# New orders of loads, ring places and steps, breaks in GpSimd's splitting, and a token shift read from PSUM, in a five-layer kernel

### What is the reference?

```python
# x: (16, 64, 512), ctx_1024: (16, 1601, 512)
x = x + xattn(norm(x), ctx, mask)    # q = xn @ Wq (16 heads x 64); kv = norm(ctx) @ Wkv (one head);
                                     # softmax(q k^T, masked) v @ Wout
                                     #   + (silu(gate) * a) @ Wff2, with a, gate = split(xn @ Wff1)
x = x + attn0(norm(x))               # 16 heads x 32, causal, 64 keys
y = norm(x)                          # token shift:
y_prev = concat([0, y[:, :-1]], axis=1)
xk = mu_k * y + (1 - mu_k) * y_prev
xr = mu_r * y + (1 - mu_r) * y_prev
x = x + sigmoid(xr @ W_r.T) * (square(relu(xk @ W_k.T)) @ W_v.T)
x = x + window(norm(x), ctx, ids, pointers)   # 3 gathered context rows for each token
x = x + attn1(norm(x))               # 16 heads x 32, with biases
x = x + ffn(norm(x))                 # layernorm(gelu(y @ ternary(W_fc).T)) @ ternary(W_proj).T
# ternary(W) = sign(W) * min(round(abs(W) / mean(abs(W))), 1)
```

### What was edited?

The output blocks of the cross-attention (xo) are loaded ahead of the proj blocks. Ring places are no longer taken in turn, but by RELEASED, a list of the order in which the blocks are let go; the late place opens at mix r. At the start the context is loaded in front of the second query block, each partition reading neighbouring rows in one piece, and the second query product becomes a step of the path. In `steps_short` the gather's index work moves up among the scores, two ff2 products move in among the values, and only the first proj block is made ternary ahead of xo, two more in the stage of the first attention. GpSimd waits for its own result after the second of the four operations on a block and after the last. The token shift is written into PSUM with a zero column; ScalarE scales the shifted part out of PSUM by 1 - mu, VectorE multiplies the other by mu and adds. The bias row of v moves ahead of the scores. `fill` is called in several places of the later layers and returns at once; bank 6 of PSUM stays held.

```diff
@@ -66,7 +66,7 @@
 UNITS = [("q", i) for i in range(2)]
 UNITS += [(n, i) for i in range(4) for n in ("ffg", "ffa")]
 UNITS += [("fc", i) for i in range(4)] + [("ff2", i) for i in range(4)]
-UNITS += [("proj", i) for i in range(4)] + [("xo", i) for i in range(2)]
+UNITS += [("xo", i) for i in range(2)] + [("proj", i) for i in range(4)]
 UNITS += [("a0", n) for n in "qkvo"] + [("mix", n) for n in "krv"]
 UNITS += [("win", n) for n in ("qj", "kj", "qi", "ki", "vj", "vi", "out")]
 UNITS += [("a1", n) for n in "qkvo"]
@@ -82,25 +82,34 @@
 LOWS, CONTEXT_LOWS = 4, 1
 
 
-def places(units, few, more):
-
-
-
-
-    order, out, last = list(range(few)), {}, {}
+RELEASED = [("q", i) for i in range(2)] + ["context"] + [(n, i) for i in range(4) for n in ("ffg", "ffa")]
+RELEASED += [("ff2", i) for i in range(2)] + [("fc", i) for i in range(4)] + [("ff2", i) for i in range(2, 4)]
+RELEASED += [("xo", 0), ("proj", 0), ("xo", 1), ("proj", 1), ("a0", "q"), ("proj", 2), ("a0", "k"), ("a0", "v"), ("proj", 3), ("a0", "o")]
+RELEASED += [("mix", n) for n in "krv"] + [key for key in UNITS if key[0] in ("win", "a1")]
+
+
+def places(units, few, context, late=0, opened=None):
+
+
+
+
+    out, last, rank = {}, {}, {place: -1 for place in range(few)}
+    rank.update({few + i: RELEASED.index("context") for i in range(context)})
     for key in units:
-        order = [few + i for i in more.get(key, ())] + order
-        place = order.pop(0)
-        order.append(place)
+        if key == opened:
+            rank.update({few + context + i: -1 for i in range(late)})
+        place = min(rank, key=lambda x: (rank[x], x))
         before = last.get(place)
         out[key] = place, out[before][1] + 1 if before else 1, before
         last[place] = key
+        rank[place] = RELEASED.index(key)
     return out
 
 
-RING_PLACES = places(UNITS, RING, {("ffa", 3): (0, 1), ("mix", "k"): (2,)})
-LOW_PLACES = places(LOWERED, LOWS, {("ffa", 2): (0,)})
+RING_PLACES = places(UNITS, RING, CONTEXT_RING, LATE_RING, ("mix", "r"))
+LOW_PLACES = places(LOWERED, LOWS, CONTEXT_LOWS)
 Q_BANK = 1, 3
+FILL_BANK = 6
 
 
...
+    scores.insert(scores.index(("ffa", 1)) + 1, ("window",))
     scores.insert(scores.index(("ffg", 3)), SUMS[0][0])
-    low_hidden = [("hlow", i) for i in range(4)]
     gsum, gamma, thr, *tern = TERNARY_STEPS[0]
-    values = values[:2] + SUMS[0][3:] + [("shift", 1, 1)] + values[2:4] + low_hidden[:2] + values[4:6] + [gsum, gamma, thr]\
-        + values[6:8] + tern[:1] + low_hidden[2:] + values[8:12] + tern[1:2] + values[12:16] + tern[2:3] + [("window",)] + values[16:20] + tern[3:] + values[20:]
+    order = start + scores + [SUMS[0][1], ("table",)] + values[:2] + [("hlow", 0), SUMS[0][2], ("ff2", 0), ("shift", 1, 1)]
+    order += values[2:4] + [SUMS[0][3], ("hlow", 1)] + values[4:6] + [gsum, gamma, thr, ("ff2", 1)] + values[6:8] + tern[:1] + values[8:10] + tern[1:2]
+    order += values[10:12] + tern[2:3] + values[12:14] + tern[3:] + values[14:16] + [("hlow", 2)] + values[16:20] + [("hlow", 3)] + values[20:]
     gsum, gamma, thr, *tern = TERNARY_STEPS[1]
-    return (start + scores + SUMS[0][1:2] + [("table",)] + SUMS[0][2:3] + values + SUMS[1] + [("ff2", 0), ("olow", 0), ("ff2", 1), ("olow", 1), ("ff2", 2)]
-            + [gsum, ("ff2", 3), gamma, thr] + tern[:2] + [("sign", 1, 2), ("sign", 1, 3), ("xo", 0), ("xo", 1)])
+    return (order + SUMS[1] + [("ff2", 2), ("olow", 0), ("ff2", 3), ("olow", 1), ("xo", 0), gsum, gamma, thr] + tern[:1]
+            + [("sign", 1, i) for i in range(1, 4)] + [("xo", 1)])
 
 
...
         mix_low = [m.take((KC, P), BF16) for _ in range(2)]
         qjT, qiT = ([m.take((KC, P), BF16), mix_low[i]] for i in range(2))
-        moved = m.take((KC, NB, S + 1))
         step = m.take((KC, P))
         kact = step
+        prevs = step, junk
         kactT = [m.take((KC, P), BF16) for _ in range(2)]
-        recept = moved.rearrange("p k b s -> p (k b s)")[:, 0:D]
+        recept = m.take((D,))
         more_ring += [m.take((KC, D)) for _ in range(LATE_RING)]
         combT = [[x.rearrange("p k n -> p (k n)").bitcast(BF16)[:, i * KC * P:(i + 1) * KC * P].rearrange("p (k n) -> p k n", k=KC)
                   for i in range(2)] for x in (qf, kf)]
...
+        zero = column(4)
+        rest_mu = column(2 * KC)
         onehot = column(6)
...
-                return before.ready(key), before.at[key][1]
+                at = paths["short"] if key[1] else before
+                return at.ready(key), at.at[key][1]
             if key[0] in ("ffg", "ffa"):
...
 
             return 2 * LAYERS.index(name) + half
+
+        def shifted(bank):
+
+            return bank[:, 0:2 * NB * (S + 1)].rearrange("p (k b s) -> p k b s", k=2, b=NB)
 
         def high_part(x):
...
             pe.wait_ge(y_ready, 1)
             turned(psum[:, 0], ybuf).then_inc(before.ready("z"), 1)
-            def queries(i):
+            keep_busy(psum[:, 2], 10)
+            def queries(i, bk):
                 key = ("q", i)
-                before.open(pe, key, Q_BANK[i])
+                bk.open(pe, key, Q_BANK[i])
                 wait_loaded(pe, key)
                 pe.wait_ge(yf_ready, 1)
-                turned_direct(psum[:, Q_BANK[i]], key).then_inc(before.ready(key), 1)
-
-            queries(0)
+                turned_direct(psum[:, Q_BANK[i]], key).then_inc(bk.ready(key), 1)
+
+            queries(0, before)
 
             before.open(pe, "head", 4, False)
...
@@ -718,7 +735,11 @@
             nc.switch_bb("pe_tail")
 
 
-            held = set()
+            held = {FILL_BANK}
+
+            def fill(n):
+
+                return
 
             def take(key, high=True):
...
@@ -758,6 +779,7 @@
 
             def attention(name):
                 n = BLOCKS[name]
+                fill(30)
                 waits = turn_y(name)
...
@@ -765,7 +787,9 @@
                     turned_product(bank, (name, x), yT, waits).then_inc(banks.ready((name, x)), 1)
                     waits = waits[:2]
 
-
+                v_bank = take((name, "v"), False)
+                pe.wait_ge(rows_loaded, 16)
+                row(v_bank, 0, 2 * n + 1, True)
                 for r in range(4):
                     key = name, "s", r
...
@@ -783,9 +807,6 @@
                             ins = pe.matmul(bank[half, keys], qf[f, m, t], kf[f, m, t], start=n == 1,
                                             stop=n == 1 or m >= KC - 2 and b == NB - 1)
                     ins.then_inc(banks.ready(key), 1)
-                v_bank = take((name, "v"), False)
-                pe.wait_ge(rows_loaded, 16)
-                row(v_bank, 0, 2 * n + 1, True)
                 wait_loaded(pe, (name, "v"))
                 product(v_bank, (name, "v"), yT, waits, first=False).then_inc(banks.ready((name, "v")), 1)
 
...
@@ -827,11 +848,14 @@
             ins.then_inc(banks.ready("four"), 1)
 
             for half in range(2):
-                bank = take(("y", "mix", half), False)
+                bank = shifted(take(("y", "mix", half), False))
                 pe.wait_ge(y_ready, y_count("mix", half))
-                for k in (2 * half, 2 * half + 1):
-                    ins = pe.transpose(bank[:, k * P:(k + 1) * P], ybuf[:, k * P:(k + 1) * P], ident[:])
+                pe.matmul(bank[:, :, :, 0], ident[:], zero.rearrange("p (k b) -> p k b", k=2), start=True, stop=True)
+                for k in range(2):
+                    sl = slice((2 * half + k) * P, (2 * half + k + 1) * P)
+                    ins = pe.transpose(bank[:, k, :, 1:S + 1], ybuf[:, sl], ident[:])
                 ins.then_inc(banks.ready(("y", "mix", half)), 1)
+            fill(12)
...
                     act.dma_start(cN[natural][0:R, kt:kt + (1 if c == 0 else 4), :],
                                   a["ctx"][b * SCTX + s0 + 100 * kt:b * SCTX + s0 + 100 * kt + w]
-                                  .rearrange("(t r) d -> r t d", r=R)).then_inc(nat_in[natural], 16)
+                                  .rearrange("(r t) d -> r t d", r=R)).then_inc(nat_in[natural], 16)
 
 
             act.dma_start(cols[:], a["columns"]).then_inc(cols_loaded, 16)
+            act.dma_start(mask_head[:], a["mask_head"]).then_inc(mask_loaded, 16)
             act.dma_start(wkv[:], a["wkv"]).then_inc(wkv_loaded, 16)
-            act.dma_start(mask_head[:], a["mask_head"]).then_inc(mask_loaded, 16)
             act.dma_start(mask_cols[:], a["mask_cols"]).then_inc(mask_loaded, 16)
             act.dma_start(mrow[96:97, 0:NB, :], a["mask_rows"][:, TAIL, :].rearrange("(o b) n -> o b n", o=1)).then_inc(mrow_in, 16)
...
@@ -1103,14 +1132,17 @@
             attention("a0")
 
             keep_x(bank_of(("a0", "o")), "mix")
-            for half in range(2):
-                key = "y", "mix", half
-                banks.wait_ready(act, key)
-                for k in (2 * half, 2 * half + 1):
-                    ins = copy(moved[:, k, :, 1:S + 1], bank_of(key)[:, k * P:(k + 1) * P].rearrange("p (b s) -> p b s", b=NB))
```

(110 more changed lines are left out.)

4 lines of the change are left out of this document (1 added, 3 removed).

### What did one profiled run look like?

The page is one execution under the profiler, slowest core; times in us unless marked ns, Lnnn a source line. Parts: engine busy times, 40 slices in busy tenths (PEclk is TensorE's granted clock), DMA queues, the critical chain, the costliest instruction groups (busy, mean ns, idle before and its releaser), DMA issues.

```text
span 272.7 us, 4303 instructions; the slowest of 8 cores (267.7 to 272.7 us)
## 1 busy us (share of the span) xinstructions
PE 211.2 (77%) x1682; PEld 138.1 (51%) x1682; DVE 170.6 (63%) x304; ACT 86.3 (32%) x124; POOL 159.1 (58%) x171
## 2 busy tenths in 40 slices
PE   7399378989798899185689763697975849896895
PEld 5399277977344343023653411645644819643452
DVE  3343579755549999536549967846499354544694
ACT  2013002037759885752001204033011011033440
POOL 8810089996799700899999908489599091000000
PEclk9889869999659999959895979586896895989999
DMA  7999999999944705997813039999500000000001
GB/s 165 276 286 217 328 397 325 343 315 341 329 186 157 272 36 184 299 334 269 287 38 102 0 131 306 321 344 370 215 12 2 0 0 2 2 0 0 0 2 38
DMA packets 9345, 49.31 MB, mean 181 GB/s; under 512 B 1543, under 2 KB 2569, under 8 KB 3945
## 3 DMA queue, kind: packets, MB, share of 16 engines
q1 hardware_dynamic: 8212, 47.84, 53.1%
q0 software_dynamic: 240, 0.79, 1.0%
q10 hardware_dynamic: 870, 0.37, 0.6%
HBM read 48.73 MB, written 0.26 MB: 180 GB/s over the span
## 4 chain that ended last, share of the span: by engine, by line
PE 43%; DVE 31%; DMA 11%; issue 6%; SPq 2%; POOL 2%; ACT 2%; another core or an unknown queue 1%; DVEq 0%; POOLq 0%; ACTq 0%
PE psum L508 18%; DMA scratch<-in_ctx 9%; PE psum L523 8%; DVE ternary L1268 8%; PE psum L928 3%; POOL low L1726 2%; DMA ring<-in_weights 2%; PE psum L901 2%; PE psum L826 2%; DVE scratch L1527 2%; SPq L1679 1%; PE psum L653 1%; PE psum L531 1%; ACT scratch L936 1%; DVE scratch L1378 1%
## 5 line engine op out<-in xcount | busy, mean ns | idle before, releaser
L1726 POOL TENSOR_TENSOR low<-ring 128x512 bf16<-128x512 f32 x72 | 84.3, 1203 | 55.2 <-DMA ring<-in_weights 47.2
L1726 POOL TENSOR_TENSOR scratch<-ring 128x512 bf16<-128x512 f32 x24 | 28.0, 1195 | 7.3 <-PE psum L508 7.3
L1726 POOL TENSOR_TENSOR low<-scratch 128x512 bf16<-128x512 f32 x28 | 29.2, 1075 | 0.0
L508 PE MATMUL psum<-yT,ring 128*128 128x128 bf16 x320 | 23.4, 238 | 4.9 <-issue 4.7
L936 ACT ACTIVATE scratch<-psum 128x512 f32<-128x512 f32 (+5 forms) x27 | 12.9, 501 | 43.5 <-PE psum L485 14.5
L508 PEld LDWEIGHTS psum<-yT,ring 128*128 128x128 bf16 x320 | 21.8, 107 | 6.4 <-issue 5.5
L1268 DVE SCALAR_TENSOR_TENSOR ternary<-ring,small,ternary 128x2048 bf16<-128x2048 f32 x5 | 21.2, 4261 | 0.4 <-DVE oT L1384 0.2
L653 PE MATMUL psum<-scratch 100*128 100x512 f32 x32 | 19.9, 719 | 1.8 <-ACT scratch L1018 1.6
L508 PE MATMUL psum<-yT,low 128*128 128x128 bf16 x176 | 14.9, 250 | 2.8 <-issue 2.3
L531 PE MATMUL psum<-yTf,ring 128*128 128x128 f32 x96 | 12.9, 300 | 3.9 <-DVE yTf L1283 3.9
L508 PEld LDWEIGHTS psum<-yT,low 128*128 128x128 bf16 x176 | 13.2, 114 | 3.3 <-issue 2.5
(11 more groups left out here) (240 smaller groups left out, 438.6 us busy)
## 6 DMA issues: line engine op xcount, KB each, us to landing
ring<-in_weights SPq DMA_DIRECT2D x32, 1024.0 KB, 15.3
scratch<-in_weights SPq DMA_DIRECT2D x10, 1024.0 KB, 10.8
scratch<-in_tail_t SPq DMA_DIRECT2D x2, 800.0 KB, 15.8
scratch<-in_ctx SPq DMA_DIRECT2D x2, 800.0 KB
X<-in_x SPq DMA_DIRECT2D x1, 256.0 KB, 3.3
win<-in_wkv ACTq DMA_DIRECT2D x1, 256.0 KB, 8.4
tokens<-ybuf SPq DMA_DIRECT2D x1, 256.0 KB, 2.0
win<-in_ctx,row_of POOLq DMA_INDIRECT x3
```

The source lines that it names most:

```text
L508: ins = pe.matmul(bank[:, sl], w[:, k, sl], x[:, k, :], start=not begun, stop=at == 2 and half == 1 and m == KC - 1 and k == KC - 1 and pa ...
L1726: ins = pool.tensor_tensor(low_of(unit)[:, k], whole(unit)[:, k], high_of(unit)[:, k], ALU.subtract)
```

### How long did it take before?

| | us |
|---|---|
| median of 3 runs | 274.84 |
| lowest, highest | 273.84, 277.36 |
| the profiled execution's own time | 274.5 |
| its span on the slowest core | 272.7 |

### What was expected?

The prediction took a long chain of small stages, no engine full, as the bound and summed the waits touched: 5 + 2 + 4 + 1 + 1 - 1 = 12 us, from 274.8 to 263 us, range 255 to 271.

### What happened to the run time?

Faster: a run takes 4.5% less time than it did.

| | us |
|---|---|
| before, median | 274.67 |
| after, median of 4 | 262.53 (261.51 to 264.45) |
| ratio, 95% interval | 0.955 (0.946 to 0.964) |
| after: the profiled execution and its slowest core's span | 261.51, 259.7 |

The account below looks back on a forecast made before the run.

Parts of the forecast that it names:

- Output blocks loaded first: End of the context layer: loading the cross-attention's output blocks ahead of proj frees TensorE's wait; about 7 us possible, 5 taken.
- the index work and the bias rows: The gather's index work and the bias rows leave the chain in part: 1 us gained.
- Context's load in front: Kernel start: context loads 1 MB earlier, in longer pieces, give 3 us there; GpSimd keeps most, leaving 1.
- Ternary pass in the first attention: First attention: breaks in GpSimd's work shorten VectorE's 10.33 us pass, returning up to 3.5 us; net 2.
- The deduction of 1.5 us for two more passes: First attention: two more ternary passes than one, one between q and k, cut the gain from 3.5 us to 2.
- Token shift: Token-shift layer: the two subtractions, 2.06 and 2.10 us, leave the chain; 4 us gained.
- The other side: Later proj blocks and passes hold the ring, next layers load late, TensorE's clock falls: 278 us; slower given 0.05.
- Breaks cost GpSimd little: GpSimd's many short breaks, together with one PSUM bank less, may cost 1 us, a guess.
- The bank of PSUM kept back: One PSUM bank less, together with GpSimd's short breaks, may cost 1 us, a guess.

### Why was the prediction right, and which of its steps were not?

The forecast was 263 us and the measured time 262.53. The total was right in part by luck: it was reached by terms that were off in both directions.

- **Main cause.** Most of the gain comes from taking VectorE out of GpSimd's way, in two stages: 4.2 us in the first attention and 7.8 in the layer of the token shift, on the mean core. GpSimd's splitting (it works out the low part of each weight block) held up VectorE operations with both inputs in SBUF. Before, the ternary pass after the softmax of the first attention, 2.3 us by itself, waited for the end of GpSimd's run of work behind the gathers and took 6.9 to 14.1 us on the eight cores, and small 128x128 operations of the shift took about 1 us each in place of 0.25 to 0.3. Breaks in GpSimd's work (a wait after every second operation) cured the first: alone in the old kernel they brought the first attention from 36.0 to 32.2 us; they left the small operations slow. For those there were two cures, each enough: the shift read from PSUM (alone, 23.2 to 16.0 us in its layer), and the new order of loads, ring places and steps, which brings GpSimd's work ahead of the shift (alone, 23.2 to 16.6).
- **Parts depend on each other.** Breaks alone gave 2.5 us and the new order alone under 1, but the two together 264.0 us, nearly 11 less. Without breaks the new order gained 7.5 us on the mean core and lost it on the slowest, where a pass between q and k was held for 14 us. Whether a core's pass began 0.2 us behind the start of GpSimd's run of work or 0.9 us ahead of it made 14.0 us or 2.3. The metric takes the slowest of 8 cores, so such a wait on one core costs as much as one on all.
- **Output blocks loaded first, 5 us forecast: fell.** The forecast read, rightly, that TensorE waited for these two blocks at the end of the context layer, and took the wait for the last one and the place in the load queue for its cure. With the blocks put back behind the proj blocks the kernel took 262.8 us, the same, and TensorE did not wait for them even so: the rest of the new order had brought them 8 us forward. TensorE's last product of the layer came 6.9 us earlier on the mean core (118.1 against 125.0), but the next statistics began only 2.6 us earlier and the normed states were written 1.8 us earlier (125.5 against 127.4), since VectorE's last ternary pass and ScalarE's sign passes, table load and copy of X stood in between. The context layer ended at 122.4 to 125.9 us in five kernels with the new order (in two of these profiles some cores had a lower clock) and at 125.0 to 127.0 in three without: 1.5 us between the means, within the spread of either group, where the blocks, the context's load, the index work and the bias rows had been given 7.
- **Context's load in front, 1 us forecast.** The forecast that GpSimd, fed by the weights behind, keeps most of this gain was right in kind: on the mean core the first score product began 4.4 us earlier (43.0 against 47.4), but TensorE then waited three times about 1 us for low parts (slowest core), and with an ff2 product moved in front the first value product began 7.8 us later (79.7 against 71.9).
- **Ternary pass in the first attention, 2 us forecast: 4.2 measured.** The mechanism was right, and so was the size of the main part: 3.5 us forecast for the breaks, 3.8 measured with them alone. The deduction of 1.5 us for two more passes was wrong. The stage had two passes before and has three now, so only one came in, and with the breaks the first two take 2.3 to 2.7 us each (4.26 on the slowest core, between q and k).
- **Token shift, 4 us forecast: 7.8 in its stage.** Only the two pairs of subtractions were counted. The multiply-adds behind them were slowed by GpSimd too (2.05 us a pair, 0.6 without), and TensorE, held for 4.6 and 2.3 us before its first products, went on at the lower of its two clocks: sixteen matmuls took 1.91 us, and 1.07 after the change. The granted clock from 160 to 185 us rose from 0.75 to 0.93. With the old shift put back into the finished kernel its layer took 17.3 us in place of 15.4 and the whole 1.5 us more, too little to be told from none: there the new order does the same.
- **The other side.** Loads held up by ring places did not come: from 125 to 160 us the DMA share rose from 0.35 to 0.86. Breaks cost GpSimd little, 4.16 us for a block in place of 4.02. The bank of PSUM kept back was not tried by itself.
- **What stays open.** The second attention gained 1.5 to 1.9 us in every kernel with the new order, and the last layer lost 0.6 to 1.2; the causes were not separated (the early bias row is one candidate for the first). With the new shift and the breaks alone the second attention was also 1.5 us shorter, but the window layer before it 1.7 us longer.

The Trainium skill, "SBUF — State Buffer", sections "SBUF: two separate sides" and "Who interferes with whom", bears on this: a VectorE instruction with two SBUF inputs contends with a GpSimd instruction that reads SBUF, one with at most one SBUF input and outside the two-port modes does not, and of two that contend the one that starts second fully blocks for the whole instruction of the other. The runs agree on the inputs: small operations with both in SBUF took 1.02 us against 0.25, those with one in PSUM 0.3 us beside GpSimd. They agree on the length in most meetings too: 1.02 us is about one GpSimd operation (1.04). They do not agree for the passes behind the gathers, which were held over up to twelve operations, 14.10 us, and there the measurement decides.

### What carries over to other kernels?

Look in the timeline for one operation whose duration varies between cores or places (here 2.3 to 14.1 us for the same shape) and see what its neighbour on the other engine does at that time; then break up the neighbour's run, move it, or take an input from PSUM. Which cure fits depends on the operation: the breaks freed the long pass and left the small operations at 1 us. Judge a reordering by the spread over the cores as well as by their mean, for a rare long hold can hide a gain of 7 us. And before a wait is priced, find the next one behind it: here TensorE's end of the layer came 6.9 us earlier and the normed states only 1.8 us, as VectorE's and ScalarE's queues were the limit then.

### What was not expected of the hardware?

The long hold was the exception. In the four profiles of kernels without breaks (before, the new shift alone, the order alone, order and shift), 211 ternary passes began while GpSimd was splitting. In 179 of them GpSimd's run did not stand directly behind the three gathers of context rows (DMA_INDIRECT); none took more than 3.25 us, and it was GpSimd's next operation that was drawn out instead, mostly from 1.0 to 3.1 us. The other 32 met the run directly behind the gathers: 30 were held until it was over (6.9 to 14.1 us), and two, on cores where a pass had already delayed a GpSimd operation of that run, took 2.5 and 3.2 us. Core 2 before shows both: two passes beside a run of twelve that took 16.14 us in place of 12, and the held pass, whose run begins behind the gather:

```profile
112.69 5.40 DVE L1268 SCALAR_TENSOR_TENSOR ternary<-scratch,small,ternary 128x2048 bf16<-128x2048 f32 x2 [2.23 <-ACT ternary L946]
...
148.09 10.33 DVE L1268 SCALAR_TENSOR_TENSOR ternary<-ring,small,ternary 128x2048 bf16<-128x2048 f32 x1
```

```profile
143.31 0.95 POOL L1750 DMA_INDIRECT win<-in_ctx,row_of  x1 [0.30 <-issue]
144.27 8.01 POOL L1726 TENSOR_TENSOR low<-scratch 128x512 bf16<-128x512 f32 x8
152.25 4.02 POOL L1726 TENSOR_TENSOR scratch<-ring 128x512 bf16<-128x512 f32 x4
```

In the longest hold a pass stood still for 11.8 us over twelve operations that kept their usual time (4.02 us for four). Whether the gathers are the reason is not shown: no run moved or removed them. It leaves a rival cure untested, to put the gathers behind the passes. The small operations of the shift before got in between GpSimd's even though these had no break, one for each of GpSimd's.

With a wait after every second operation the longest pass in the first attention was 4.26 us after the change. A pass holds up GpSimd too: four operations that met it took 6.10 us in place of 4.16 in the profile after:

```profile
134.40 4.26 DVE L1301 SCALAR_TENSOR_TENSOR ternary<-ring,small,ternary 128x2048 bf16<-128x2048 f32 x1
```

```profile
134.46 6.10 POOL L1761 TENSOR_TENSOR low<-ring 128x512 bf16<-128x512 f32 x4
140.63 4.16 POOL L1761 TENSOR_TENSOR low<-scratch 128x512 bf16<-128x512 f32 x4
```
